# Local output projection in f32r products of split values and weights, with the low half queued later

**Trace summary.** How to read it: one execution, slowest core, us unless ns; L and a number is a source line. 1 busy time by engine, 2 the same in 40 slices (tenths; PEclk the granted TensorE clock), 3 DMA queues, 4 the chain that set the end, 5 groups by cost and what they waited for, 6 DMA issues and landing times.

```text
span 836.6 us, 19957 instructions
## 1 busy us (share of the span) xinstructions
PE 812.5 (97%) x7374; PEld 705.4 (84%) x7374; DVE 520.7 (62%) x1509; ACT 517.6 (62%) x2088; POOL 258.4 (31%) x225
## 2 busy tenths in 40 slices
PE   7999989999999999999999999999999999999996
PEld 4799979998999899878888888888888777887774
DVE  3379976766767687853755346555576765754554
ACT  2687759766985898366665567645765456633332
POOL 1142413421422345103441033501353035735000
PEclk9999999999999999999999999999999999999999
DMA  9710000110000010200011000110011003211000
GB/s 276 242 53 32 33 27 13 38 38 14 25 32 32 14 36 29 76 1 2 24 37 45 1 2 32 36 38 1 8 34 40 26 14 134 77 52 33 7 8 13
DMA packets 32887, 35.01 MB, mean 42 GB/s; under 512 B 4256, under 2 KB 31008, under 8 KB 32800
## 3 DMA queue, kind: packets, MB, share of 16 engines
q1 hardware_dynamic: 30416, 30.46, 10.9%
q0 software_dynamic: 960, 2.62, 1.0%
q10 hardware_dynamic: 1424, 0.81, 0.4%
HBM read 16.58 MB, written 13.11 MB: 35 GB/s over the span
## 4 chain that ended last, share of the span: by engine, by line
PE 82%; DVE 9%; ACT 5%; issue 1%; DMA 1%; ACTq 0%; POOL 0%; DVEq 0%
PE psum L1339 16%; PE psum L673 11%; PE psum L709 8%; PE psum L1453 6%; PE psum L714 4%; PE psum L1474 4%; PE psum L1373 4%; PE psum L654 4%; PE psum L1484 3%; PE psum L1430 3%; PE psum L1380 2%; ACT cross_probs L414 2%; PE psum L619 2%; PE psum L689 1%; PE psum L1461 1%; PE psum L1300 1%
## 5 line engine op out<-in xcount | busy, mean ns | idle before, releaser
L414 ACT ACTIVATE cross_probs<-psum,cross_mx 128x77 f32<-128x77 f32 x512 | 160.7, 383 | 36.8 <-DVE cross_mx L492 36.6
L889 POOL TENSOR_TENSOR window_E<-window_E,window_wrc 128x768 f32<-128x768 f32 x64 | 93.6, 1474 | 228.7 <-DVE window_wrc L1250 228.4
L331 POOL TENSOR_TENSOR cross_probs<-cross_probs,cross_rc 128x1232 f32<-128x1232 f32 x32 | 72.1, 2252 | 208.3 <-DVE cross_rc L569 208.3
L414 ACT ACTIVATION_READ_ACCUMULATOR cross_probs<-psum,cross_mx 128x1 f32 x512 | 130.4, 265 | 0.0
L943 ACT ACTIVATE window_E<-psum,window_wmx 128x192 f32<-128x192 f32 x256 | 103.7, 437 | 23.4 <-DVE window_wmx L1199 23.3
L709 PE MATMUL psum<-cross_Uhi,cross_pThi 128*128 128x256 f32 x320 | 80.6, 291 | 0.1
L709 PE MATMUL psum<-cross_Ulo,cross_pThi 128*128 128x256 f32 x320 | 78.0, 283 | 0.0
L1199 DVE TENSOR_REDUCE window_wmx<-psum 128x4 f32<-128x768 f32 x64 | 58.2, 951 | 9.2 <-PE psum L1380 8.5
L1453 PE MATMUL psum<-window_WoT,window_OT 128*128 128x256 f32 x256 | 62.0, 385 | 1.0 <-ACT window_OT L984 1.0
L492 DVE TENSOR_REDUCE cross_mx<-psum 128x6 f32<-128x462 f32 (+1 forms) x96 | 53.0, 574 | 15.6 <-PE psum L673 15.5
L709 PEld LDWEIGHTS psum<-cross_Uhi,cross_pThi 128*128 128x128 f32 x320 | 61.0, 191 | 0.8 <-DVE cross_x1b L552 0.3
(11 more groups left out here) (252 smaller groups left out, 1942.7 us busy)
## 6 DMA issues: line engine op xcount, KB each, us to landing
all_XR<-x SPq DMA_DIRECT2D x4, 1024.0 KB, 12.1
x_rows<-cross_x1b SPq DMA_DIRECT2D x32, 128.0 KB, 1.7
all_XR<-cross_x1b SPq DMA_DIRECT2D x32, 128.0 KB, 2.0
z_rows<-all_XR SPq DMA_DIRECT2D x32, 128.0 KB, 1.7
out<-window_outb SPq DMA_DIRECT2D x32, 128.0 KB, 1.7
window_Wst<-WqkvT SPq DMA_DIRECT2D x1, 1536.0 KB, 6.3
cross_WqT<-xWqT SPq DMA_DIRECT2D x1, 1024.0 KB, 13.5
cross_Wo<-xWo SPq DMA_DIRECT2D x1, 1024.0 KB, 14.0
```

The source lines that it names most:

```text
L331: pool.tensor_tensor(pr, pr, cols(rc[:, t % 2], M), ALU.mult).then_inc(probs_made, 1)
L414: ins = act.activation(probs[:, t % 4, at], banks_s[j][:, M * hd - c0:M * (hd + 1) - c0], ACT.Exp, bias=mx[:, t % 2, hd:hd + 1], accum_out ...
L889: pool.tensor_tensor(e, e, cols(rc[:, t % 2, 4 * g:4 * g + 4], 3 * W), ALU.mult).then_inc(probs_made, 1)
```

**Starting point.**

| | us |
|---|---|
| time, median of 3 runs | 839.64 (838.67 to 841.42) |
| time of the profiled execution | 838.45 |
| its span | 836.6 |
| busy PE / DVE / ACT / POOL | 812.5 / 520.7 / 517.6 / 258.4 |
| granted TensorE clock, mean | 0.998 |
| L1453 products, all 256 records | 62.0 busy |
| idle of PE just before L1453 | 1.0 |

**Computes.**

```python
def local_attn(x, Wqkv, Wout):
    q, k, v = map(towin, jnp.split(x @ Wqkv.T, 3, axis=-1))
    ke, ve = (expand(k), expand(v))                      # window and its two neighbours
    sim = jnp.einsum('bhnid,bhnjd->bhnij', q, ke) * SCALE
    sim = jnp.where(valid[None, None, :, None, :], sim, -1000000000.0)
    attn = jax.nn.softmax(sim, axis=-1)
    o = jnp.einsum('bhnij,bhnjd->bhnid', attn, ve)
    o = o.transpose(0, 2, 3, 1, 4).reshape(b, n, H * DH) # 1024 x 512 for each batch row
    return o @ Wout.T                                    # 512 -> 256: the projection that is changed

x = x + jnp.tanh(g_xattn[0]) * xattn(layernorm(x), ctx, Wq, Wk, Wv, Wo, bo)
x = x + jnp.tanh(g_ffn[0]) * ffn(layernorm(x), ...)      # light = local_attn(...), plus the routed part
```

**Modification.** The copy of the values' output out of PSUM now writes f32r (`OThi`), and VectorE makes the rest, `OTlo = bank_v - OThi`. The weights are split once in the same way (`Wohi` by ScalarE, `Wolo` by GpSimd). Instead of four float32 products a tile there are twelve f32r products: eight of `OThi` with `Wohi` and `Wolo` where the four were, and four of `OTlo` with `Wohi` behind the edges' transposes. `OTlo` is made behind the maxima of tile t on VectorE in the first three batch rows (ahead of them in the fourth), and the addition to the rows moves behind the copy of the edges' probabilities.

```diff
--- before.py
+++ after.py
@@ -752,7 +752,8 @@
         VS = s.sb("VS", [P, TB, HP, DH])
         WoT = s.sb("WoT", [P, HP, C])
         k["gam"], k["nk"], k["NK"], k["NV"] = s.sb("gam", [P, CC]), s.sb("nk", [P, HP]), s.sb("NK", [P, HP * H]), s.sb("NV", [H, IN])
-        OT = s.sb("OT", [P, HP * P])
+        OThi, OTlo = s.sb("OThi", [P, HP * P], F32R), s.sb("OTlo", [P, HP * P], F32R)
+        Wohi, Wolo = s.sb("Wohi", [P, HP, C], F32R), s.sb("Wolo", [P, HP, C], F32R)
         outb = s.sb("outb", [P, 2, C])
         null, ones, masked, SM, Z, one, part4 = li.null, li.ones, li.masked, li.SM, li.Z, li.one, li.part4
         blocks, fold, rows, bits, ranks, token = li.blocks, li.fold, li.rows, li.bits, li.ranks, li.token
@@ -799,6 +800,7 @@
         recip_made, probs_made = s.sem("w_recip"), s.sem("w_probs")
         p_turned, pT_made, pTe_made = s.sem("w_p_turned"), s.sem("w_pT"), s.sem("w_pTe")
         pv_done, oT_made = s.sem("w_pv"), s.sem("w_oT")
+        oTlo_made, wohi_made, wolo_made = s.sem("w_oTlo"), s.sem("wohi_made"), s.sem("wolo_made")
         projected, z_made, out_made = s.sem("w_projected"), s.sem("z_made"), s.sem("out_made")
         k["scale_step"], k["zeroed"], k["null_loaded"], k["hw_loaded"] = scale_step, zeroed, null_loaded, hw_loaded
         k["z_made"], k["z_stored"], k["out_stored"] = z_made, z_stored, out_stored
@@ -861,6 +863,9 @@
             pool.wait_ge(k["cross_pv"], NT)
             pool.memset(k["NK"][:], 0.0).then_inc(zeroed, 1)
             pool.memset(k["NV"][:], 0.0).then_inc(zeroed, 1)
+
+            pool.wait_ge(wohi_made, 1)
+            pool.tensor_tensor(flat(Wolo[:]), flat(WoT[:]), flat(Wohi[:]).bitcast(F32), ALU.subtract).then_inc(wolo_made, 1)
 
             def gather(g, pair):
 
@@ -958,6 +963,9 @@
                         log_sum(1)
                     if first and n == 8:
                         renew(1)
+                    if first and n == GH - 1:
+                        act.wait_ge(w_loaded, 16)
+                        act.activation(flat(Wohi[:]), flat(WoT[:]), ACT.Copy).then_inc(wohi_made, 1)
                 for t in range(TB + 2):
                     u = t - 2
                     if u >= 0:
@@ -981,7 +989,7 @@
                             li.high(act, b + 1, m)
                     if u >= 0:
                         act.wait_ge(pv_done, b * TB + u + 1)
-                        act.activation(OT[:], bank_v[:], ACT.Copy).then_inc(oT_made, 1)
+                        act.activation(OThi[:], bank_v[:], ACT.Copy).then_inc(oT_made, 1)
                     if ahead:
                         li.high(act, b + 1, 3)
                     if stage == "descend" and t % (TB // 2) == TB // 2 - 1 and t < TB:
@@ -1139,6 +1147,11 @@
                     for j in range(2):
                         to, of = slice(W * j, W * (j + 1)), slice(W * (1 - j), W * (2 - j))
                         dve.tensor_copy(VS[to, t], V[of, t].rearrange("p (x j n) -> p x j n", j=2, n=DH)[:, :, j]).then_inc(vs_made, 1)
+
+            def low_values(i):
+
+                dve.wait_ge(oT_made, i + 1)
+                dve.tensor_tensor(OTlo[:], bank_v[:], OThi[:].bitcast(F32), ALU.subtract).then_inc(oTlo_made, 1)
 
             def batch_row(b, stage, first=False, last=False):
 
@@ -1185,6 +1198,8 @@
                     index_queries()
                 for t in range(TB + 3):
                     v = t - 3
+                    if stage == "name" and 0 <= v < TB:
+                        low_values(b * TB + v)
                     renewed_here = stage == "descend" and t == HB
                     if stage == "descend" and t < TB and not renewed_here:
                         if t == 0:
@@ -1199,6 +1214,8 @@
                             dve.tensor_reduce(mx[:, t % 2].rearrange("p (g i j) -> p g j i", i=2, j=2)[:, g],
                                               k["psum"][:, 2 * g:2 * g + 2, 0:6 * W].rearrange("p j (i m) -> p j i m", m=3 * W),
                                               AX_X, ALU.max, negate=True).then_inc(max_made, 1)
+                    if stage != "name" and 0 <= v < TB - 1:
+                        low_values(b * TB + v)
                     if t == 0:
                         swap_values(b, range(HB))
                         if stage == "name":
@@ -1214,15 +1231,15 @@
                         li.scale_shift(dve, b + 1, 1)
                         li.normalise(dve, b + 1, 3)
                         li.low(dve, b + 1, 0)
+                    if 0 <= t - 2 < TB:
+                        u = b * TB + t - 2
+                        dve.wait_ge(p_turned, 3 * (u + 1))
+                        dve.tensor_copy(flat(pTe[:]), ps[4]).then_inc(pTe_made, 1)
                     if v >= 0:
                         i = b * TB + v
                         xt = flat(XR[:, bass.ds(i, 1)])
                         dve.wait_ge(projected, i + 1)
                         dve.scalar_tensor_tensor(xt, bank_o[:, 0:C], tg[:, 1:2], xt, ALU.mult, ALU.add).then_inc(z_made, 1)
-                    if 0 <= t - 2 < TB:
-                        u = b * TB + t - 2
-                        dve.wait_ge(p_turned, 3 * (u + 1))
-                        dve.tensor_copy(flat(pTe[:]), ps[4]).then_inc(pTe_made, 1)
                     if renewed_here:
                         first_sum(b * 2 + 2)
                         next_sum(update_slot(b, t, 1))
@@ -1234,6 +1251,7 @@
                         li.low(dve, b + 1, 1)
                         li.scale_shift(dve, b + 1, 3)
                         li.low(dve, b + 1, 2)
+                        low_values(b * TB + TB - 1)
                         li.low(dve, b + 1, 3)
                     if stage == "descend" and t < TB:
                         next_sum(update_slot(b, t, 2))
@@ -1401,7 +1419,6 @@
 
                 pe.wait_ge(ylo_made, b * TB + TB)
                 if first:
-                    pe.wait_ge(w_loaded, 16)
                     pe.wait_ge(sum_kept, 1)
                 for t in range(TB + 3):
                     u, v = t - 2, t - 3
@@ -1440,6 +1457,8 @@
                     if v >= 0:
                         i = b * TB + v
                         pe.wait_ge(oT_made, i + 1)
+                        if v == 0:
+                            pe.wait_ge(wolo_made, 1)
                         if v >= 1:
                             pe.wait_ge(z_made, i)
 
@@ -1449,9 +1468,8 @@
                             pe.wait_ge(idx_made, 2)
                         if stage == "bisect" and t == TB:
                             pe.wait_ge(bit_step, 3 * TB * 2 + 3)
-                        for p in range(HP):
-                            ins = pe.matmul(bank_o[:, 0:C], OT[:, P * p:P * (p + 1)], WoT[:, p], start=(p == 0), stop=(p == HP - 1))
-                        ins.then_inc(projected, 1)
+                        for n, (w, p) in enumerate((w, p) for w in (Wohi, Wolo) for p in range(HP)):
+                            pe.matmul(bank_o[:, 0:C], OThi[:, P * p:P * (p + 1)], w[:, p], start=(n == 0), stop=False)
                     if ahead:
                         li.turn(pe, b + 1, 2)
                     if 0 <= u < TB:
@@ -1460,6 +1478,13 @@
                         for p in range(HP):
                             ins = pe.transpose(ps[4][:, P * p:P * (p + 1)], flat(E[:, u % 3, 2 * p:2 * p + 2])[:, P:2 * P], ident[:])
                         ins.then_inc(p_turned, 1)
+                    if v >= 0:
+                        pe.wait_ge(oTlo_made, b * TB + v + 1)
+                        for p in range(HP):
+                            ins = pe.matmul(bank_o[:, 0:C], OTlo[:, P * p:P * (p + 1)], Wohi[:, p], start=False, stop=(p == HP - 1))
+                        ins.then_inc(projected, 1)
+                    if 0 <= u < TB:
+                        i = b * TB + u
                         pe.wait_ge(pT_made, 2 * (i + 1))
                         for p in range(HP):
                             for j in range(2):
```

**Predicted.** TensorE was taken to bound the windowed stage. Two "descend" rows at about +1 to +2 us each, "bisect" about -2.3 and "name" about -3 were summed to -2 to -3 us, likeliest 836.8 us, range 830 to 843 us.

**After the run.** Run time stayed within half a per cent, up by 0.36%.

The changed kernel takes 842.82 us (median, 841.20 to 846.44) against 839.66 us (837.92 to 841.77): ratio 1.0036, 95% interval 1.0026 to 1.0047. It is slower by about 3 us.

The account below looks back on a forecast made before the run.

Parts of the forecast that it names:

- the step that failed: Fourth batch row ("name"): the low values come first there, so the shorter TensorE queue shows as gain, about -3 us.
- the shorter queue: TensorE, each tile: twelve f32r products take 1.44 us against 1.81 for four float32 ones, 0.37 us less, at most 12 us.
- The premise: Windowed stage: TensorE is busy nearly all the time, so what its queue saves or newly waits for is the time.
- Descend: First two batch rows: the wait for low values outweighs the saved 0.37 us a tile, about +1 to +2 us each.
- The wait: Tiles of "descend": low values are ready at 419.3, TensorE is done at 418.8 and waits 0.5 us.
- the 1 us forecast: Where the routing's sums share the tile: the later VectorE costs up to 1 us once a batch row.
- The tiles behind the last maxima: Tiles after a row's last maxima: counted as gaining too, from the 0.37 us shorter queue.
- Bisect: Third batch row: maxima start 1.05 us ahead of the projection, low values come in time, gain stands, about -2.3 us.
- the passages: Three changes of batch row: the low values delay the next row's last low part by some 0.3 us each.
- The sum itself: Whole kernel: the rows' gains and losses sum to -2 to -3 us, likeliest 836.8 us.
- The 0.59 us for the subtraction: VectorE, each tile: making the low values takes a subtraction of about 0.59 us, behind the two maxima.
- The other side: "Descend": VectorE's extra 0.6 us reaches the next maxima, 16 tiles lose 0.5 us or more each, 844 us; slower: 0.22.

**Why the prediction was wrong.**

The prediction was -2.8 us, from 839.6 to 836.8 us, and the kernel came out 3.2 us slower, at 842.82 us against 839.66 us. The main cause is the subtraction that makes the low values, 0.6 us of VectorE in every tile: its own time in the fourth batch row, and TensorE's wait for it in the first two. With that work and the wait left out and TensorE's twelve products kept, the kernel took 830.6 us, 10 us less than before the change; with it, it is 3 us more. In what follows an interval is the time from one tile's copy of the values' output to the next tile's, some 5 to 10 us; each row has seven.

**The fourth row: the step that failed.** The prediction called TensorE the bound of the whole windowed stage, and so gave the fourth row ("name") the full gain of the shorter queue, about -3 us, because the low values come first there and are ready in time. They were, but the row became 1.41 us slower (47.74 to 49.15), and that is 4.4 of the 6.0 us by which the sum was off. What sets the pace in that row's longer intervals is not TensorE's queue but a loop of VectorE and ScalarE: reciprocal, copy of shifted values, statistics, maxima, exponentials, reciprocal. It took 7.43 us. A subtraction of 0.61 us put into it ahead of the maxima made it 8.03 us, and with the subtraction left out it was 7.43 us, although TensorE had less to do. With the low products not waiting for it, but the subtraction kept in place, it stayed 8.04 us. Placed behind the maxima it is no better: TensorE then idled 1.14 us for it in one tile, tiles took 8.1 to 8.2 us and the kernel 844.2 us. Only the shorter intervals behind the last maxima gave something back: with the subtraction left out the whole row gained 1.88 us, not 3.

**Two engines that both look full.** The premise rested on TensorE being 97% busy over the kernel with hardly a wait listed. In the fourth row TensorE's queue and the other loop were about equally long, and then only the loop's own sum tells. The Trainium skill, Perfetto Trace Analysis, Identifying the Most-Contended Engine, warns that a matmul busy share "is not a good measure of how close you are to roofline". Its reason is another, that pipelined matmuls look smaller in the trace; what this case adds is a queue made shorter in a stage that reads over 95% busy, with intervals of 7.43 us before and after.

**The shorter queue: a gain, but oversized, and helped by something else.** The forecast was 1.81 us for four float32 products against 1.44 us for twelve f32r ones, 0.37 us less. The eight high products take 1.04 us and the four low ones 0.65 us, 1.69 us together. A first product behind float32 work starts 0.20 us ahead of the second, the others 0.12 us apart, and the same 0.2 us passes from the last low product to the float32 work behind it; that second step was paid behind the edges' transposes before, which take 0.36 us instead of 0.53. From the first product to the values TensorE thus needs 2.04 us instead of 2.34: 0.30 us less, not 0.37. Yet without the low values' work the third row's tiles went from 7.79 to 7.29 us, 0.49 us less. The other 0.19 us are in the products with the values, 1.02 us instead of 1.21. The last of them waits in the program for VectorE's copy of the edges' probabilities, which the new order puts ahead of the addition; that this wait is the 0.19 us is read from the timelines, not tested by a run. The Trainium skill, FP8 and Floating Point Precision, TensorE Precision Notes, says "True FP32: 4 passes through PE array". The trace comes near it: 1.81 us for four is 0.45 us each, 3.8 times the 0.12 us of an f32r product of the same shape.

**"Descend": right in kind, just above the upper end in size.** Some +1 to +2 us was forecast for each of the first two rows, and +2.12 us came twice. The wait came as worked out: the low values end 2.4 us behind the start of the maxima, and TensorE waited 0.45 us in one such tile, 6.7 us over the kernel. In the tile with the routing's log sums the interval went from 9.06 to 10.11 us, the 1 us forecast. What was missed is a tile that was counted as a gain:

**The tiles behind the last maxima.** They were given -0.37 us each. The first of them in "descend" went from 5.74 to 6.49 us. Timeline of the changed kernel there:

```profile
441.64 1.28 ACT L921 ACT_TABLE_LOAD   x1
...
442.94 0.29 ACT L921 ACTIVATE window_lnc<-window_kept_sum,local_rows 128x1 f32<-128x1 f32 x1
443.14 1.06 ACT L974 ACTIVATE window_wpT<-psum 128x512 f32<-128x512 f32 x2
443.26 0.22 DVE L1027 SCALAR_TENSOR_TENSOR window_T<-window_lnc,local_rows,window_base 128x1 f32<-128x1 f32 x1 [1.78 <-ACT window_lnc L921]
...
443.77 0.66 PE L1479 MATMUL psum<-all_ident,window_E 128*128 128x128 f32 x4 [0.59 <-ACT window_wpT L974]
443.88 0.68 DVE L1154 TENSOR_TENSOR window_OTlo<-psum,window_OThi 128x512 fp32r<-128x512 f32 x1
...
444.62 0.74 PE L1484 MATMUL psum<-window_Wohi,window_OTlo 128*128 128x256 f32 x4 [0.19 <-DVE window_OTlo L1154]
```

In the kernel before, TensorE turned the edges 1.73 us after its first float32 product. ScalarE's copy, which the transposes need, stands behind a logarithm and the load of its table (1.28 us), so the eight high products end early, TensorE waits 0.59 us for the copy, and the transposes begin 1.79 us after the first product, no earlier than before. What was saved ahead of them is lost, and the four low products now stand behind them. This alone makes the interval 6.02 us, as the kernel without the low values' work shows. The other 0.47 us came with the low values: VectorE comes to them only after it has waited 1.78 us for the same logarithm. In the third row, which has no logarithm, the same interval did shrink, from 5.73 to 5.22 us. The tile with the routing's log sums gained nothing either: its interval was 9.07 us without the low values' work against 9.06 us before the change. ScalarE's copy lets the transposes begin 1.50 us after the first product (1.73 us before), the four low products follow them, and VectorE's routing sum, for which TensorE waits next, comes no sooner.

**"Bisect" and the passages: near in size, in part by luck.** -2.3 us was forecast for the third row and -2.73 came; the gain behind it was 0.30 us from the products and 0.19 us that nobody had counted. The passages between the rows were given 0.3 us each and cost 0.24, 0.24 and 0.08 us. With the low values' work left out they were 0.3 us shorter each than before the change, so the low values cost 0.57, 0.59 and 0.38 us there and the shorter queue gave 0.3 back.

**The sum itself.** The four rows as forecast add up to -3.3 to -1.3 us, and to -2.4 to -0.4 us with the 0.3 us at each of the three changes of row, which were not added in. The likeliest 836.8 us lies 1.4 us below the middle of that, and still every value of it is a gain. The 0.59 us for the subtraction was the mean of two shapes: the 128x512 ones last 0.68 us and the 128x256 ones 0.41. It did no harm, since VectorE starts its next instruction 0.60 us behind the start of a 128x512 one.

**The order of VectorE's two last steps.** The prediction put no price on it. On the kernel before, with this alone, the time was 842.8 us against 840.5 us, nearly the whole measured loss, and yet it is no cause: with the old order put back into the changed kernel it took 856.0 us. With float32 products the sum is complete ahead of the edges' transposes and the addition fits into their time; with the split it is complete behind them, and then the copy has to go first.

**The other side.** The way that the prediction named for a slower kernel, VectorE's extra 0.6 us reaching the next tile's maxima, was right in its mechanism, but it named the wrong row: it was the fourth, where 2.63 of the 3.29 us that the low values cost remained when TensorE no longer waited for them. In the second row it was 1.16 of 3.95 us, and the wait of TensorE was the greater part.

What is still open: whether the fourth row would follow TensorE's queue if GpSimd's multiply did not stand beside VectorE's copy of shifted values, which takes 1.44 us there and 0.29 us with GpSimd idle.

**What to carry to other kernels.**

A split into high and low halves moves work from the matmul engine to the one that subtracts; price it at both ends: how late the low half is when its products could start, and whether the subtraction falls into a loop that some other pair of engines closes once a tile. To find such a loop, take one tile and add up the steps from an instruction to its next instance by what released each; if the sum is the tile's interval, a shorter queue elsewhere gives nothing and what is put into it counts in full, as here, where 0.61 us more made 7.43 us into 8.03. Price what a queue saves only where nothing else holds up its next step: in the first two rows two tiles of each gave nothing, because the next step waited for ScalarE or VectorE. When one instance of an interval is longer than its twins, look at the granted clock of that stretch first. An order of two steps is good or bad only together with the place at which their inputs become ready, so test it inside the kernel that it belongs to: here the same swap cost 2.4 us in one kernel and saved 13 us in the other.

**What the runs showed of the hardware that was not expected.**

The first f32r product behind float32 work on TensorE started 0.20 us ahead of the second, where the following ones stood 0.12 us apart, and the float32 products behind the last started 0.21 us after it, so a group of four between float32 work took 0.65 us and not 0.48.

VectorE's copy of 64x256 float32 values from SBUF to SBUF took 0.29 us with GpSimd idle, and up to 1.49 us beside a GpSimd multiply of 128x768 values, most of them ending about 0.15 us behind the end of a multiply. Short overlaps did not show: some copies of 0.29 us overlapped a multiply for 0.24 us.

In two profiled executions the granted TensorE clock fell to its lower level for 3.4 us inside the windowed stage, and the interval around it was 1.2 and 1.5 us longer than the same interval at the full clock.
